# Conditioned attention and quantized feed-forward on 8 cores: another bank for the down products, a shorter second scale, fewer fillers, all calls reordered

## The edit

The down products of the first three pairs go to bank 6 in place of bank 3 and so wait for other readers; the fillers use bank 7. Three groups of fillers (3, 5 and 3 products) are dropped and one of 13 becomes one of 5. The second scale takes two column operations of VectorE where it took three (four for the last pair): `sc2` column 3 now holds a limit, which GpSimd prepares with two more operations a pair in `back1`, and `back2` reads one more column. `last_limit` is new. The call lists of all engines are reordered, over the whole kernel; the diff below shows the functions, and of the lists the second half of TensorE's, ScalarE's and VectorE's. The lists of the first half (q/k/v products, attention) and GpSimd's list are cut.

```diff
...
@@ -530,10 +529,8 @@
 
                 if f == 0:
                     pe.wait_ge(a_qk, 2 * JOBS)
-                elif f < LAST:
+                else:
                     pe.wait_ge(a_y1, f)
-                else:
-                    pe.wait_ge(d_out, f - 2)
                 for m in range(KC):
                     mm = pe.matmul(bank[3][:, m * P:(m + 1) * P], gT[:, m, :], had, start=True, stop=True)
...
@@ -596,13 +593,11 @@
                 pe.wait_ge(a_q2t, f + 1)
                 if f == 0:
                     pe.wait_ge(d_fready, 4)
-
-                if f + 2 < NPAIR:
-                    pe.wait_ge(a_y1, f + 3)
+                    pe.wait_ge(a_g, NPAIR)
                 else:
                     pe.wait_ge(d_out, f)
                 for k in range(FC):
-                    mm = pe.matmul(bank[3], q2T[:, k, :], down_w[:, k, :], start=(k == 0), stop=(k == FC - 1))
+                    mm = pe.matmul(bank[6], q2T[:, k, :], down_w[:, k, :], start=(k == 0), stop=(k == FC - 1))
                 mm.then_inc(s_down, 1)
 
...
             turn_q1(2)
+            cond2(3)
+            up(2, 0)
+            up(2, 1)
+            turn_q2(0)
+            hadamard1(3)
             hadamard2(1, 0)
-            up(2, 0)
-            cond2(3)
-            up(2, 1)
             hadamard2(1, 1)
-            turn_q2(0)
-            fill_c(3, 3)
+            turn_q1(3)
             down(0)
-            hadamard2(2, 0)
-            turn_q2(1)
-            hadamard1(3)
-            hadamard2(2, 1)
-            fill_c(3, 5)
-            turn_q1(3)
-            down(1)
             up(3, 0)
             up(3, 1)
+            hadamard2(2, 0)
+            hadamard2(2, 1)
+            turn_q2(1)
+            hadamard2(3, 0)
+            down(1)
             turn_q2(2)
-            fill_c(3, 3)
+            hadamard2(3, 1)
             down(2)
-            hadamard2(3, 0)
-            hadamard2(3, 1)
-            keep_clock(13, up_w[:, 0, :], bank[6])
+            keep_clock(5, up_w[:, 0, :], bank[7])
             last_turn_q2(1)
             last_turn_q2(0)
             fill_c(3, 2)
...
             copy_q1t(2)
+            split_u(1, 0)
+            copy_g(3)
             split_u(1, 1)
             relu(2, 0)
-            copy_g(3)
+            relu(2, 1)
             square(2, 0)
-            relu(2, 1)
             square(2, 1)
             copy_q2t(0)
+            scale_y1(3)
             split_u(2, 0)
+            copy_q1t(3)
+            split_u(2, 1)
             scale_y2(1)
-            split_u(2, 1)
-            copy_q2t(1)
-            scale_y1(3)
-            copy_q1t(3)
-            scale_y2(2)
             relu(3, 0)
             square(3, 0)
+            split_u(3, 0)
+            copy_q2t(1)
+            scale_y2(2)
+            split_u(3, 1)
             copy_q2t(2)
-            split_u(3, 0)
-            split_u(3, 1)
             scale_y2(3)
...
@@ -1144,19 +1136,25 @@
                 dve.wait_ge(s_f2, 2 * LAST + half + 1)
                 dve.tensor_reduce(last_max[:, half:half + 1], bank[4 + half], AX.X, ALU.max, apply_absolute_value=True).then_inc(d_lastmax, 1)
 
+            def last_limit():
+
+                dve.wait_ge(p_fold1, 2 * NPAIR)
+                dve.wait_ge(d_lastmax, 1)
+                dve.scalar_tensor_tensor(sc2[:, LAST % 2, 0:1], last_max[:, 0:1], 1.0 / QB, sc2[:, LAST % 2, 3:4], ALU.mult, ALU.max).then_inc(d_max2, 1)
+
             def scale2(f):
-                dve.wait_ge(p_fold1, f + 1)
+                largest, least = sc2[:, f % 2, 0:1], sc2[:, f % 2, 3:4]
                 if f == LAST:
                     dve.wait_ge(d_lastmax, 2)
-                    dve.tensor_tensor(sc2[:, f % 2, 0:1], last_max[:, 0:1], last_max[:, 1:2], ALU.max).then_inc(d_max2, 1)
+                    largest, least = last_max[:, 1:2], sc2[:, f % 2, 0:1]
+                else:
+                    dve.wait_ge(p_fold1, 2 * f + 2)
                 dve.wait_ge(d_max2, f + 1)
                 if f >= 2:
                     dve.wait_ge(p_back2, f - 1)
-                dve.tensor_scalar(sc2[:, f % 2, 2:3], sc2[:, f % 2, 0:1], sc2[:, f % 2, 1:2], EPS, ALU.mult, ALU.max).then_inc(d_lim2, 1)
+                dve.scalar_tensor_tensor(sc2[:, f % 2, 2:3], largest, 1.0 / QB, least, ALU.mult, ALU.max).then_inc(d_lim2, 1)
                 dve.wait_ge(d_lim2, f + 1)
-                dve.reciprocal(sc2[:, f % 2, 3:4], sc2[:, f % 2, 2:3]).then_inc(d_inv2, 1)
-                dve.wait_ge(d_inv2, f + 1)
-                dve.tensor_scalar(sc2[:, f % 2, 4:5], sc2[:, f % 2, 3:4], sc2[:, f % 2, 1:2], QB, ALU.mult, ALU.mult).then_inc(d_scale2, 1)
+                dve.reciprocal(sc2[:, f % 2, 4:5], sc2[:, f % 2, 2:3]).then_inc(d_scale2, 1)
...
@@ -1173,7 +1171,7 @@
                     dve.wait_ge(a_fround, 3)
                 if f >= 2:
                     dve.wait_ge(s_stored[f % 2], 16 * (f // 2))
-                dve.scalar_tensor_tensor(out_sb[:, f % 2, :], bank[3], sc2[:, f % 2, 5:6], x_in[:, f, :], ALU.mult, ALU.add).then_inc(d_out, 1)
+                dve.scalar_tensor_tensor(out_sb[:, f % 2, :], bank[6], sc2[:, f % 2, 5:6], x_in[:, f, :], ALU.mult, ALU.add).then_inc(d_out, 1)
...
             max2(0)
+            round1(2)
             scale2(0)
-            split_o(3)
-            max1(2)
-            scale1(2)
             farthest_stage(1, 0)
-            round1(2)
-            lo_u(1, 0)
             add_x(3)
             farthest_stage(1, 1)
-            clip(1, 1)
             round2(0)
+            turn_g(3)
+            lo_u(1, 0)
             lo_u(1, 1)
-            turn_g(3)
             farthest_stage(2, 0)
-            max2(1)
-            scale2(1)
-            lo_u(2, 0)
-            farthest_stage(2, 1)
-            round2(1)
-            add_out(0)
-            lo_u(2, 1)
             max1(3)
             scale1(3)
+            farthest_stage(2, 1)
             round1(3)
+            max2(1)
+            lo_u(2, 0)
+            scale2(1)
+            lo_u(2, 1)
+            add_out(0)
+            round2(1)
+            last_square()
+            farthest_stage(3, 0)
+            lo_u(3, 0)
             max2(2)
             scale2(2)
+            farthest_stage(3, 1)
+            round2(2)
+            lo_u(3, 1)
+            last_max2(0)
+            last_limit()
             add_out(1)
-            round2(2)
-            last_square()
-            farthest_stage(3, 0)
-            farthest_stage(3, 1)
-            lo_u(3, 0)
-            lo_u(3, 1)
-            add_out(2)
-            last_max2(0)
             last_max2(1)
             scale2(3)
             last_round2()
+            add_out(2)
             last_copy_q2t(1)
             last_copy_q2t(0)
             last_add_out(0)
...
@@ -1371,10 +1370,16 @@
 
                 pool.wait_ge(d_lim1, f + 1)
                 pool.wait_ge(d_ftotal, 2)
+                pool.wait_ge(d_scale1, f + 1)
                 if f >= 2:
                     pool.wait_ge(d_scale2, f - 1)
+                    pool.wait_ge(p_back2, f - 1)
+                pool.tensor_scalar(sc1[:, f % 2, 5:6], sc1[:, f % 2, 2:3], wsum[:, 0, 4:5], D ** 0.5, ALU.mult, ALU.mult).then_inc(p_back1, 1)
                 pool.tensor_scalar(sc1[:, f % 2, 4:5], sc1[:, f % 2, 1:2], wsum[:, 0, 3:4], D ** -0.5, ALU.mult, ALU.mult).then_inc(p_back1, 1)
-                pool.wait_ge(p_back1, f + 1)
+                pool.wait_ge(p_back1, 2 * f + 1)
+                pool.tensor_scalar(sc2[:, f % 2, 3:4], sc1[:, f % 2, 5:6], sc1[:, f % 2, 5:6], FF ** 0.5 * EPS / QB,
+                                   ALU.mult, ALU.mult).then_inc(p_fold1, 1)
+                pool.wait_ge(p_back1, 2 * f + 2)
                 pool.tensor_scalar(sc2[:, f % 2, 1:2], sc1[:, f % 2, 4:5], sc1[:, f % 2, 4:5], FF ** -0.5,
                                    ALU.mult, ALU.mult).then_inc(p_fold1, 1)
 
@@ -1383,7 +1388,8 @@
                 pool.wait_ge(d_ftotal, 5)
                 if f >= 2:
                     pool.wait_ge(d_out, f - 1)
-                pool.tensor_scalar(sc2[:, f % 2, 5:6], sc2[:, f % 2, 2:3], wsum[:, 1, 3:4], 1.0 / QB, ALU.mult, ALU.mult).then_inc(p_back2, 1)
+                pool.wait_ge(p_fold1, 2 * f + 2)
+                pool.tensor_scalar(sc2[:, f % 2, 5:6], sc2[:, f % 2, 2:3], sc2[:, f % 2, 1:2], wsum[:, 1, 3:4], ALU.mult, ALU.mult).then_inc(p_back2, 1)
 
             for e in range(2):
...
```

More of the change, by code:

```diff
@@ L223, in adaln_attn_ffn @@
         d_lim2 = sem("d_lim2")
-        d_inv2 = sem("d_inv2")
         d_scale2 = sem("d_scale2")
@@ L383, in fill_c @@
                 pe.wait_ge(a_g, c + 1)
-                keep_clock(n, up_w[:, 0, :], bank[6])
+                keep_clock(n, up_w[:, 0, :], bank[7])
             def condition(dst, rows, w, on_top=False):
@@ L656, in _ @@
             qk(4)
+            qk(5)
             cond1(2)
             cond1(3)
-            qk(5)
             qk(6)
@@ L665, in _ @@
             qk(10)
+            qk(11)
             v_product(0)
-            turn_p(0, 0)
-            qk(11)
```

(220 more changed lines are left out.)

## The computation

```python
h  = conditioned(x, w1[itok_B_0_7]) + bias      # 64x64 matrix chosen per batch
x  = x + softmax(q k^T / sqrt(32) + alibi, causal) v @ Wo.T   # q, k, v from h, 16 heads
g  = conditioned(x, w2[itok_B_1_198])
def act_quant(x):                                # per token, 8 bits
    scale = 127 / clip(max(abs(x)), 1e-5, None)
    return clip(round(x * scale), -127, 127) / scale
def hbitlinear(x, w):                            # w is made ternary: round(w / mean(abs(w)))
    return act_quant(fwht(x)) @ ternary(w).T     # fwht: normalized Walsh-Hadamard transform
x  = x + hbitlinear(square(relu(hbitlinear(g, w_up))), w_down)   # 512 -> 1024 -> 512
```

## The kernel as it stood

| | before |
|---|---|
| time, median of 3 runs (lowest to highest) | 125.25 us (124.55 to 126.86) |
| the profiled execution's own time | 126.08 us |
| its span on the slowest core (all cores) | 124.3 us (122.4 to 124.3 us) |
| TensorE (PE) busy | 115.2 us, 93% of the span |
| VectorE (DVE) busy | 83.1 us, 67% |
| ScalarE (ACT) busy | 77.3 us, 62% |
| GpSimd (POOL) busy | 40.2 us, 32% |
| TensorE's share of the chain that ended last | 61% |

### Profiler output for the unedited kernel

How to read it: one execution, slowest core, us unless ns; L and a number is a source line. 1 busy time by engine, 2 the same in 40 slices (tenths; PEclk the granted TensorE clock), 3 DMA queues, 4 the chain that set the end, 5 groups by cost and what they waited for, 6 DMA issues and landing times.

```text
span 124.3 us, 3209 instructions; the slowest of 8 cores (122.4 to 124.3 us)
## 1 busy us (share of the span) xinstructions
PE 115.2 (93%) x1330; PEld 92.2 (74%) x1330; DVE 83.1 (67%) x155; ACT 77.3 (62%) x129; POOL 40.2 (32%) x52
## 2 busy tenths in 40 slices
PE   6989999999999999969997999899998999979981
PEld 1848899989899888858886978697684584738360
DVE  2387784149971599617976879437968936794661
ACT  4017968725597985799866597787676544850200
POOL 2000000773879515429745603780001511000000
PEclk9999999988888999999999999999999999999999
DMA  4689999999000069400000000000000020202002
GB/s 47 183 259 285 270 300 369 332 305 312 34 13 11 3 175 341 167 11 5 0 0 5 5 0 0 0 5 0 0 5 0 0 84 8 84 0 84 3 0 84
DMA packets 5870, 11.78 MB, mean 95 GB/s; under 512 B 672, under 2 KB 1056, under 8 KB 5856
## 3 DMA queue, kind: packets, MB, share of 16 engines
q1 hardware_dynamic: 5728, 11.45, 29.8%
q0 software_dynamic: 128, 0.13, 0.3%
HBM read 10.53 MB, written 1.05 MB: 93 GB/s over the span
## 4 chain that ended last, share of the span: by engine, by line
PE 61%; DMA 13%; ACT 9%; DVE 7%; issue 4%; SPq 3%; DVEq 0%; ACTq 0%
PE bank L419 23%; PE bank L580 13%; DMA hid<-downT 7%; DMA s<-wqT 6%; PE bank L560 6%; PE bank L538 3%; PE bank L605 3%; PE bank L480 3%; ACT u L869 2%; PE bank L506 2%; PE bank L393 2%; PE bank L489 2%; PE bank L628 1%; SPq L327 1%; PE bank L374 1%
## 5 line engine op out<-in xcount | busy, mean ns | idle before, releaser
L580 PE MATMUL bank<-had_signs,u_hi 128*128 128x512 f32 x32 | 13.2, 412 | 0.5 <-DVE u_lo L1132 0.4
L1360 POOL TENSOR_TENSOR s<-s,srow 128x512 f32<-128x512 f32 x8 | 8.4, 1046 | 14.9 <-DVE srow L1075 14.8
L580 PE MATMUL bank<-had_signs,u_lo 128*128 128x512 f32 x32 | 12.6, 395 | 0.0
L1347 POOL TENSOR_TENSOR wv_lo<-v_kd,wv_hi 128x1024 fp32r<-128x1024 f32 x2 | 4.7, 2382 | 19.6 <-ACT wv_hi L748 19.6
L1053 DVE SCALAR_TENSOR_TENSOR s<-bank,cst_sb 128x512 f32<-128x512 f32 x8 | 5.2, 687 | 8.5 <-PE bank L480 8.5
L289 POOL TENSOR_TENSOR gT<-gT 128x256 f32<-128x256 f32 x12 | 8.5, 734 | 5.6 <-ACT gT L807 5.3
L1386 POOL TENSOR_SCALAR sc<-sc,wsum 128x1 f32<-128x1 f32 x4 | 1.1, 264 | 26.0 <-DVE sc L1155 26.0
L419 PE MATMUL bank<-h_hi,wq_hi 128*128 128x256 f32 x32 | 9.3, 292 | 0.0
L560 PE MATMUL bank<-q1T,up_w 128*128 128x128 bf16 x128 | 8.2, 219 | 1.1 <-issue 0.9
L419 PE MATMUL bank<-h_hi,wq_lo 128*128 128x256 f32 x32 | 9.2, 286 | 0.0
L419 PE MATMUL bank<-h_lo,wq_hi 128*128 128x256 f32 x32 | 9.2, 286 | 0.0
(11 more groups left out here) (143 smaller groups left out, 341.8 us busy)
## 6 DMA issues: line engine op xcount, KB each, us to landing
x_in<-x SPq DMA_DIRECT2D x4, 256.0 KB, 6.8
k_bd<-wkT SPq DMA_DIRECT2D x4, 256.0 KB, 6.1
s<-wqT SPq DMA_DIRECT2D x4, 256.0 KB, 7.8
v_kd<-wvT SPq DMA_DIRECT2D x1, 1024.0 KB, 11.5
late<-upT SPq DMA_DIRECT2D x1, 1024.0 KB, 15.9
hid<-upT SPq DMA_DIRECT2D x1, 1024.0 KB, 17.9
late<-downT SPq DMA_DIRECT2D x1, 1024.0 KB, 8.2
hid<-downT SPq DMA_DIRECT2D x1, 1024.0 KB, 8.4
```

The lines of the kernel that those rows point to most:

```text
L580: mm = pe.matmul(dst, piece[:, 4 * half + m, :], block_signs[m], start=(m == 0 and piece is u_hi), stop=(m == 3 and piece is u_lo))
L1347: pool.tensor_tensor(part(w_lo["wv"], *k), staged("wv", *k), part(w_hi["wv"], *k).bitcast(F32), ALU.subtract).then_inc(p_wvlo, 1)
L1360: pool.tensor_tensor(s[:, c % 2, heads(r), :], s[:, c % 2, heads(r), :], srow[:, 2, heads(r)].unsqueeze(2).broadcast_to([P, 8, T]), ALU.mu ...
```

## Timing with the edit

Change in run time: -5.5%.

The changed kernel took 119.38 us (median; 118.24 to 120.9 us), the kernel before 125.5 us beside it (124.55 to 126.86 us). The ratio is 0.945, with a 95% interval of 0.934 to 0.956. The ratio leaves out the slower runs, among them two of the four of the changed kernel, in which some cores showed a lower granted clock; by it the gain is 6.9 us, by the medians 6.1 us.

A forecast was written before the change was run, and what follows sets the result against it. TensorE, busy for 93% of the span, was taken to bound the kernel where the change acts. Gains of 3.3, 1.9 and 0.7 us sum to 5.9 us; losses leave some 4.1 us, so 121.0 us, range 118.5 to 124.2 us.

The forecast's parts named there:

- Three groups of fillers and the waits behind them: TensorE's list: five fillers 1.09 us, two groups of three 1.3 us, waits of 0.47 us twice; together about 3.3 us saved.
- The third pair's down product moved behind the last transform: End of TensorE's list: the 1.90 us product moves to where fillers stood and TensorE has nothing else to do.
- The second scale: Between the last pair's maximum and its rounding: two operations, about 0.55 us, replace scale operations and gaps; 0.7 us go.
- Three losses taken off the sum: Given back from the 5.9 us: late additions perhaps 1 us, VectorE's shorter stretch perhaps 0.5 us, addition before last copies 0.3 us.
- The 1 us for the last pair's first-transform additions on VectorE: These additions, 1.55 us, now come just ahead of the product needing them, with less TensorE work in front: perhaps 1 us lost.
- The 0.5 us for VectorE's tighter stretch: VectorE must fit almost the same work into a shorter stretch: perhaps 0.5 us lost.
- the addition ahead of the last copies: At the kernel's end, an addition now stands ahead of the last copies: 0.3 us lost.
- a risk of 5 us on the slow side: Attention half: reordered lists let VectorE or ScalarE block TensorE, 5 us of new waits, 126.5 us; slower by over 2%: 0.08.

## Review

### Why the prediction was right in direction, and too small

The main cause of the gain is the order of the calls in the second half of the kernel, above all of TensorE's. The changed second half alone, with the first half as before, brought a ratio of 0.958 (5.3 of 125.5 us) out of 0.945, and in its trace the stretch from the end of the second pair's second transform to the end of the last pair's took 14.0 us, as in the changed kernel, in place of 20.7 us. Putting only the last pair's up product back behind the third pair's second transform, in TensorE's list alone, made the changed kernel as slow as the kernel before (ratio 1.007); 1.7 us of the 7.8 us that this cost are a lower clock behind the wait, which the kernel before did not have. In the changed trace TensorE is busy for all of the 18 us before the last transform ends, without a filler. Neither the new bank of the down products nor the new order of the other engines was tested alone. In the trace before, the only waits in front of the down products were two of 0.47 us for ScalarE's copies, and the first transforms had none, so no wait for the old bank is seen there.

- *Three groups of fillers and the waits behind them, 3.3 us predicted.* The traces give 3.5 us less of both in that stretch. The prediction priced the fillers at 0.22 us each, but joined them to the waits; that joining was needed, because with the fillers alone taken out of the kernel before the ratio was 0.998 (0.992 to 1.005). Most of them stood in time that TensorE had to wait anyway: without them it waited 1.12 us in place of 0.47 us behind two of the transpositions, and 0.48 us where five fillers had taken 1.09 us.
- *The third pair's down product moved behind the last transform, 1.9 us.* Put back ahead of the transform's second half alone, it cost 3.2 us: its 1.9 us and 1.36 us of waiting. The size of the term was right. The wait ended with VectorE's addition, which must first read the bank, 0.16 us after the copied operand was there.
- *The second scale, 0.7 us.* The traces show 0.85 us less from the last maximum to the rounding. With the old scale put back alone the ratio was 0.946, which can't be told from 0.945; the trace of that run has an end longer by 0.7 us. The size is shown in the traces alone.
- *Three losses taken off the sum, 1.8 us.* This step failed. The 1 us for the last pair's first-transform additions on VectorE did not come: they end 0.05 us before the product that reads them starts, and TensorE had no idle time in front of it. The 0.5 us for VectorE's tighter stretch is not seen either: TensorE had no idle time from 90 to 108 us (it waited 0.63 us for VectorE just ahead of that, at 86 us). Only the addition ahead of the last copies came, 0.43 us in place of 0.3 us (0.92 to 1.35 us from the second rounding step to the copies).
- *The first half.* The prediction gave it no term, only a risk of 5 us on the slow side. Its lists alone, in the kernel before, brought 0.8 us (ratio 0.9935, interval 0.988 to 0.999). The second and the first half, each alone, make 6.1 us together, the whole change 6.1 us by the medians and 6.9 us by the ratio.

So 121.0 us was predicted (125.25 less 4.1 us is 121.15 us) and 119.38 us measured, inside the range of 118.5 to 124.2 us; two of the four runs, at 118.24 and 118.38 us, lie just below it. The second half alone brought 5.3 us, between the 4.1 us that were forecast and the 5.9 us of the sum before something was given back. The mechanism predicted for the gain, useful products in TensorE's list in place of fillers and waits, is the one the runs show. That the gain hangs on the last up product's place, the prediction did not say; it counted the pieces that this place makes possible.

The granted clock of 0.81 in the trace before is not the main cause: thirteen later runs of the kernel before had a mean granted clock of 0.997 or more on every core and still took 125.05 to 126.51 us. It may hold some of the 1.8 us that the changed kernel had gained in the traces by the end of the second pair's second transform. With the fillers alone taken out, the lists up to there are those of the kernel before and the granted clock was 1.0, and that point came at 94.20 us in place of 94.67 us; 0.5 us is thus an estimate, from two runs and two cores. The Trainium skill, "TensorE: Matmul & The Clock Gate", section "Seeing it yourself", tells of a current limit that takes a whole die to 13/16 of the clock (0.81) when several of its cores run dense products, and holds it while the load lasts. The trace before agrees in the level, 0.81 from 25 to 35 us; it does not agree in how long it held, as the granted clock was back at 1.0 from 40 us on with TensorE still busy for 10.0 of 10 us, and the changed kernel shows no such stretch in its profile under the same kind of load.

### What to carry to other kernels

A filler in a busy engine's list can be the sign of a wait and not the wait itself: here, taking the fillers out alone changed the time by 0.2%, within the noise, and the gain came when other useful calls stood in their place. Look for the long chain of one item through the other engines, and put products of other items between its start and its end; work that nobody waits for belongs behind the last call that sets the end (here a down product of 1.7 us, which lengthened nothing there). A loss that is assumed from an engine's busy share should be read at the call that waits; here two of three such losses had no call that waited for them.

### What the runs showed that had not been expected

With the last pair's up product put back behind the third pair's second transform, the changed kernel took 7.8 us more, where 3.6 us were expected. Part of that was the clock: TensorE did nothing for 3.68 us, then the granted clock was 0.53 over the next 3.36 us, and a product took 0.63 us where it takes 0.39 us at 1.0. A wait on the critical engine was paid a second time behind it. The Trainium skill, "TensorE: Matmul & The Clock Gate", section "What's actually happening", states that inactivity takes the clock from 2.4 to 1.2 GHz and activity releases it; the trace agrees, with 1.0 granted again from 111.6 us on. In the kernel before, a group of three fillers, a transposition and the third down product kept TensorE busy for 2.98 of the 3.66 us of the same chain, and the granted clock behind it was 1.0. With the fillers taken out of the kernel before, TensorE was busy for 2.19 of 3.50 us in the same place, and the granted clock behind it was 1.0 as well.
